# Column pairs in 4 KB runs, six squares of the matrix held in SBUF and turned in place, and another start and last bank, in a one-core graph kernel

**Trace summary.** The page is one execution under the profiler, slowest core; times in us unless marked ns, Lnnn a source line. Parts: engine busy times, 40 slices in busy tenths (PEclk is TensorE's granted clock), DMA queues, the critical chain, the costliest instruction groups (busy, mean ns, idle before and its releaser), DMA issues.

```text
span 1041.8 us, 11917 instructions
## 1 busy us (share of the span) xinstructions
PE 927.4 (89%) x4290; PEld 457.8 (44%) x4290; DVE 485.1 (47%) x1313; ACT 261.8 (25%) x709; POOL 74.6 (7%) x88
## 2 busy tenths in 40 slices
PE   5999999998999999898788899999999999999600
PEld 4565665665665434333223353444444444334300
DVE  6786856666531535435256433342124211455545
ACT  3676655554544412211000130000000000000000
POOL 4000000000000000000000010111102200000173
PEclk9999999999999999999999999999999999999855
DMA  9999999999999999999999999999989998995012
GB/s 308 398 417 419 420 421 420 422 422 420 423 420 403 375 393 400 408 412 391 387 387 406 409 418 421 421 388 348 349 294 361 368 353 318 372 422 211 17 37 44
DMA packets 99599, 375.64 MB, mean 361 GB/s; under 512 B 19344, under 2 KB 19408, under 8 KB 71760
## 3 DMA queue, kind: packets, MB, share of 16 engines
q1 hardware_dynamic: 86352, 297.81, 73.7%
q10 hardware_dynamic: 9216, 67.11, 15.3%
q0 software_dynamic: 3968, 9.90, 2.9%
HBM read 305.59 MB, written 69.21 MB: 360 GB/s over the span
## 4 chain that ended last, share of the span: by engine, by line
PE 77%; DMA 13%; POOL 3%; DVE 3%; issue 3%; ACT 0%; SPq 0%; POOLq 0%; DVEq 0%; ACTq 0%
PE pe_far L776 28%; PE pe_near L779 18%; DMA arena<-in_adj_dram 13%; PE pe_turn L749 10%; PE pe_rows L857 4%; POOL vectors L722 3%; PE pe_more L749 3%; PE pe_far L779 2%; PE pe_far L821 2%; PE pe_more L821 2%; PE pe_turn L801 2%; PE pe_near L801 2%; PE pe_flip L850 1%; PE pe_rows L1026 1%; PE pe_turn L938 1%
## 5 line engine op out<-in xcount | busy, mean ns | idle before, releaser
L776 PE MATMUL pe_far<-arena,vectors 128*128 128x512 f32 x672 | 296.9, 595 | 0.6 <-DVE vectors L1580 0.5
L779 PE MATMUL pe_near<-arena,vectors 128*64 128x512 f32 x880 | 212.3, 608 | 7.6 <-ACT half_sums L1135 5.0
L776 PEld LDWEIGHTS pe_far<-arena,vectors 128*128 128x128 f32 x672 | 124.9, 191 | 143.3 <-issue 142.3
L1313 DVE MAX8 top<-arena 128x8 f32<-128x512 f32 x256 | 158.3, 681 | 61.7 <-DMA arena<-in_adj_dram 58.4
L1110 ACT ACTIVATE arena<-pe_turn 128x512 f32<-128x512 f32 x240 | 137.1, 595 | 138.2 <-PE pe_turn L749 137.0
L749 PE MATMUL pe_turn<-ident,arena 128*128 128x128 f32 x960 | 124.6, 281 | 16.9 <-issue 9.6
L749 PEld LDWEIGHTS pe_turn<-ident,arena 128*128 128x128 f32 x960 | 109.3, 144 | 59.0 <-issue 47.6
L779 PEld LDWEIGHTS pe_near<-arena,vectors 128*64 128x64 f32 x880 | 56.1, 137 | 111.2 <-issue 84.0
L712 POOL DMA_INDIRECT pulled_sums<-in_adj_dram,cut_no_u x32 | 30.5, 952 | 793.0 <-DVE vectors L1305 586.6
L1567 DVE TENSOR_TENSOR sums<-pe_far,sums 64x512 f32<-64x512 f32 x14 | 9.6, 683 | 150.4 <-PE pe_far L776 150.4
L833 PE MATMUL pe_turn<-arena,vectors 128*64 128x512 f32 x224 | 54.0, 603 | 14.0 <-DMA arena<-in_adj_dram 13.9
(11 more groups left out here) (180 smaller groups left out, 679.5 us busy)
## 6 DMA issues: line engine op xcount, KB each, us to landing
arena<-turned_scratch SPq DMA_DIRECT2D x153, 1024.0 KB, 10.2
arena<-in_adj_dram SPq DMA_DIRECT2D x128, 1024.0 KB, 18.3
turned_scratch<-arena ACTq DMA_DIRECT2D x64, 1024.0 KB, 8.4
vectors<-in_x_dram SPq DMA_DIRECT2D x8, 128.0 KB, 14.1
feats_scratch<-below SPq DMA_DIRECT2D x8, 128.0 KB, 3.0
out_dram<-shared SPq DMA_DIRECT2D x4, 256.0 KB, 2.6
pulled_sums<-in_adj_dram,cut_no_u POOLq DMA_INDIRECT x32, 7.9
vectors<-feats_scratch,neighbour_u POOLq DMA_INDIRECT x32, 2.4
```

Of the source, the lines that this page charges most:

```text
L776: ins = pe.matmul(bank[:, :], vectors[:, k * PB + b, slot:slot + 2, :].rearrange("p a f -> p (a f)"), tile, start=(first and b == 0), stop ...
L779: ins = pe.matmul(bank[side(b), :], vectors[:, k * PB + b, slot, :], tile, start=(first and b < 2), stop=(last and b >= 2))
L1313: ins = dve.max(top8[:, m, :], lying(square, m))
```

**Starting point.**

- median of 3 timed runs: 1041.7 us (1040.93 to 1042.49)
- profiled execution, its own time: 1043.66 us
- its span: 1041.8 us
- TensorE matmuls (PE): 927.4 us busy, 89%, 4290 instructions
- TensorE weight loads (PEld): 457.8 us, 44%
- VectorE (DVE): 485.1 us, 47%
- ScalarE (ACT): 261.8 us, 25%
- GpSimd (POOL): 74.6 us, 7%
- HBM read / written: 305.59 MB / 69.21 MB, 360 GB/s over the span
- loads of 1 MB from `adj`: 128
- loads of 1 MB from `turned_scratch`: 153
- writes of 1 MB to `turned_scratch`: 64
- chain that ended last: PE 77%, DMA 13%, POOL 3%, DVE 3%, issue 3%

**Task.**

```python
# layer 0: two hops, each needs adj @ x
for k in range(2):
    x = tanh(concatenate([adj @ x, x], axis=1) @ W[k])
# layer 1: GCN, needs the column sums of adj and adj.T @ z
deg = adj.sum(axis=0) + 1.0
dinv = rsqrt(deg)
z = dinv[:, None] * (x @ W)
out = relu(dinv[:, None] * (adj.T @ z + z) + b)
# layer 2: Chebyshev, three products with adj
terms = [x, L @ x]
for _ in range(2, 4):
    terms.append(2.0 * (L @ terms[-1]) - terms[-2])
out = einsum('kni,kio->no', stack(terms), weight)
# layer 3: attention over the rows of A = adj, 8 heads of 8
scores = leaky_relu(a_self.T[:, :, None] + a_neigh.T[:, None, :], 0.2)
scores = scores + (-1e10 * (1.0 - A))[None]
out = relu(softmax(scores) @ feats + bias)
```

**Change tried.**

- **Pairs everywhere in the pulls.** The squares that the second hop turns again are now chosen by pairs of columns (`AGAIN`), and they and all pulls are loaded as halves of pairs, in runs of 4 KB. The pull by column works on pairs of column panels too, from the last row panel upwards, and each pair ends in one bank.
- **Six places held.** Six squares (panels 0 and 1 against 2, 3 and 4) are swapped in place instead of the seven of panel 0. Their turned form isn't written in the first hop. The three squares of panel 0 and the three of panel 1 lie in six places; after the swap each of these six is written to a second DRAM tensor (`swapped_scratch`), and the second Chebyshev product reads them from there.
- **Start.** The first square comes as four loads of 128 rows with a semaphore each, and its transposes go in that order; the first four squares of the first hop are single loads (two before); the small weights are loaded only after the fourth load, and VectorE prepares them four scans later.
- **Last bank.** The features of the last panel of the third product go to `pe_turn[0]` and no longer wait for `pe_rows`.
- The order of `pulled_rows`, belows and norms around the pulls changes (`Y2_ORDER`, panel 7 last), and the first guess of the inverse root takes one VectorE instruction in place of two.

```diff
+AGAIN = {0: (2, 3), 1: (2, 3), 2: (3,), 3: (3,)}
 def is_early(i, k):
-    return i > 3 or (k - i) % 2 == 0
+    return k // 2 not in AGAIN.get(i, ())
...
 def is_kept(stage, i, k):
-    return k < i or is_early(i, k) if stage == HOP1 else not is_early(i, k)
+    if stage == HOP1:
+        return k < i and not is_swapped(k, i) or k >= i and is_early(i, k)
+    return not is_early(i, k)
+
+HELD_TO = 5
+
+def is_swapped(k, r):
+    return k < 2 and 1 < r < HELD_TO
...
-def column_pulls(k):
-    return [(COLUMN, k, r) for r in range(k + 1, PANELS)]
+def column_pulls(c):
+    return [(COLUMN, c, r) for r in range(PANELS - 1, 2 * c + 1, -1)]
...
-    seq += column_pulls(6) + column_pulls(5) + column_pulls(4) + pulls(ROW_ORDER[HOP2][-1])
-    seq += column_pulls(3) + column_pulls(2) + column_pulls(1) + belows(6) + belows(5) + belows(4)
-    seq += column_pulls(0) + belows(3) + belows(2) + belows(1) + belows(0)
+    seq += column_pulls(2) + column_pulls(1)[:-1] + pulls(ROW_ORDER[HOP2][-1]) + column_pulls(1)[-1:]
+    seq += column_pulls(0) + belows(6) + belows(5) + belows(4) + belows(3) + belows(2) + belows(1) + belows(0)
...
+WEIGHTS_AFTER = 4
...
 def is_paired(stage, i, k):
-    return stage == HOP1 and (i > 0 or k > 1)
+    return stage == HOP1 and (i > 0 or k > 3) or stage == HOP2 and is_again(i, k)
+
+SWAPS = [(1, 2), (1, 3), (0, 2), (0, 3), (1, 4), (0, 4)]
+Y2_ORDER = (6, 5, 4, 3, 2, 1, 0, 7)
...
     if is_paired(*item):
-        return [(HOP1, i, c // 2, half) for half in range(2)]
+        return halves(HOP1 if stage == HOP1 else PULL, i, c // 2)
     if stage == PULL:
-        return [(HOP2 if is_again(i, k) else PULL, i, k) for k in pair(i, c)]
+        return halves(PULL, i, c)
+    if stage == COLUMN:
+        return halves(COLUMN, c, i)
+    if stage == CHEB2 and c < i and is_swapped(c, i):
+        return halves(CHEB2, i, c // 2)
     if stage == BELOW:
-        return [(BELOW, i, r) if i else (COLUMN, i, r) for r in pair(i + 1, c)]
+        return [load for r in pair(i + 1, c)
+                for load in (halves(COLUMN, r, i // 2) if is_swapped(i, r) else [(BELOW, i, r)])]
     return [item]
+
+def halves(stage, i, c):
+    return [(stage, i, c, half) for half in range(2)]
...
+        def feats_bank(i):
+            if i == ROW_ORDER[CHEB3][-1]:
+                return pe_turn[0][:, :].rearrange("p (b n) -> p b n", b=PB)
+            return pe_rows
...
+                if gone[0] == COLUMN and gone[2] == 0 and is_swapped(0, gone[1]):
+                    sp.wait_ge(swapped_stored[gone[1]], 32)
...
+                    if stage == CHEB2:
+                        sp.wait_ge(swapped_stored[i], 32)
+                        sp.dma_start(arena[:, SLOT[square] * TILE:(SLOT[square] + 1) * TILE], swapped_dram[i, half])\
+                            .then_inc(loaded[SLOT[square]], 16)
+                        return
...
-            load(LOAD_LIST[0])
+            def load_first():
+                s = SLOT[LOAD_LIST[0]]
+                for m in range(PB):
+                    signal = first_loaded[m] if m < PB - 1 else loaded[s]
+                    sp.dma_start(slot_of(s)[:, m, :], adj[m * P:(m + 1) * P, 0:PANEL]).then_inc(signal, 16)
+            load_first()
...
+            behind = LOAD_LIST[WEIGHTS_AFTER - 1]
+            pool.wait_ge(loaded[SLOT[behind]], 16 * LOADS[behind])
             for source, w, k in wb_loads:
...
-            def pull_column(k):
-                pe.wait_ge(evacuated, PB * len(TURN_LIST))
-                need(pe, column_taken, PANELS - 2 - k - 1)
-                for square in column_pulls(k):
-                    r = square[2]
-                    have(square)
+            def pull_column(items):
+                for item in items:
+                    _, c, r = item
+                    if r == PANELS - 1:
+                        pe.wait_ge(evacuated, PB * len(TURN_LIST))
+                        if c == 0:
+                            pe.wait_ge(column_taken, 1)
+                    for load in loads_of(item):
+                        have(load)
                     for m in range(PB):
-                        ins = pe.matmul(bank_of(square)[side(m), :], z[:, r * PB + m, :], slot_of(SLOT[square])[:, m, :],
-                                        start=(r == k + 1 and m < 2), stop=(r == PANELS - 1 and m >= 2))
+                        for k in pair(0, c):
+                            ins = pe.matmul(bank_of(item)[side(k), :], z[:, r * PB + m, :], lying((COLUMN, r, k), m),
+                                            start=(r == PANELS - 1 and m == 0), stop=(r == 2 * c + 2 and m == PB - 1))
                     ins.then_inc(pulled, 1)
...
+            for n, (k, r) in enumerate(SWAPS):
+                act.wait_ge(swapped, PB * (n + 1))
                 for b in range(PB):
-                    act.activation(slot_of(SLOT[COLUMN, 0, r])[:, b, :], swap_bank(b)[:, :], ACT.Copy)\
-                        .then_inc(swapped_back, 1)
+                    act.activation(lying((COLUMN, r, k), b), swap_bank(b)[:, :], ACT.Copy).then_inc(swapped_back, 1)
+                if k == 0:
+                    act.wait_ge(swapped_back, PB * (n + 1))
+                    for half in range(2):
+                        at = SLOT[COLUMN, r, 0, half] * TILE
+                        act.dma_start(swapped_dram[r, half], arena[:, at:at + TILE]).then_inc(swapped_stored[r], 16)
```

More of the change, by code:

```diff
@@ L44 @@
 W_H1A, W_H1X, W_H2A, W_H2X, W_GCN, W_C0, W_C1, W_C2, W_C3, W_GAT = range(10)
-S_H1, S_H2, S_GCN, S_ONE, S_C3 = range(5)
+S_H1, S_H2, S_ONE, S_C3 = range(4)
 S_EVEN, S_ODD, S_C2 = range(3)
@@ L169 @@
 TURN_NO = {s: n for n, s in enumerate(TURN_LIST)}
+WEIGHTS_AFTER = 4
 SCAN_NO = {s: n for n, s in enumerate(squares(HOP1))}
 def last_scan(load):
-    if len(load) == 4:
+    if len(load) == 4 and load[0] == HOP1:
         return max(SCAN_NO[HOP1, load[1], k] for k in (2 * load[2], 2 * load[2] + 1))
@@ L326, in bank_order @@
     rows.append(("hop2", ROW_ORDER[HOP2][-1]))
-    rows += [("pulled", k) for k in range(PANELS - 1, -1, -1)]
+    rows += [("pulled", k) for k in Y2_ORDER]
     for i in ROW_ORDER[CHEB1]:
@@ L442, in build @@
         stored = [sem(f"stored{s}") for s in range(TILES)]
+        first_loaded = [sem(f"first_loaded{m}") for m in range(PB - 1)]
         x_loaded = [sem(f"x_loaded{i}") for i in range(PANELS)]
@@ L460, in build @@
         swapped_back = sem("swapped_back")
+        swapped_stored = [sem(f"swapped_stored{r}") for r in range(PANELS)]
         summed = sem("summed")
@@ L545, in lying @@
         def lying(square, m):
-            if not is_paired(*square):
+            stage, i, k = square
+            if (stage, i, k) in SLOT:
                 return slot_of(SLOT[square])[:, m, :]
-            _, i, k = square
-            start = SLOT[HOP1, i, k // 2, m // 2] * TILE + (2 * (m % 2) + k % 2) * PANEL
+            start = SLOT[PULL if stage == HOP2 else stage, i, k // 2, m // 2] * TILE + (2 * (m % 2) + k % 2) * PANEL
             return arena[:, start:start + PANEL]
@@ L555, in tile_of, with turned_block @@
             return slot_of(RING + tile_slot(square) if square in TURN_NO else SLOT[square])
+        def turned_block(square, b):
+            return tile_of(square)[:, b, :] if square in TURN_NO else lying(square, b)
         def sums_of(stage, i):
@@ L637, in load @@
                 if len(square) == 4:
-                    _, i, c, half = square
+                    stage, i, c, half = square
+                    if stage == CHEB2:
[3 more added lines that the diff above has]
+                        return
                     rows, two = i * PANEL + half * (PANEL // 2), 2 * PANEL
@@ L735, in have, with turn_first @@
                     pe.wait_ge(loaded[SLOT[square]], 16 * LOADS[square])
+            def turn_first(square):
+                for m in range(PB):
+                    if m < PB - 1:
+                        pe.wait_ge(first_loaded[m], 16)
+                    else:
+                        have(square)
+                    for b in range(PB):
+                        ins = pe.transpose(turn_bank(b)[:, m * P:(m + 1) * P],
+                                           lying(square, m)[:, b * P:(b + 1) * P], ident[:, :])
+                        if m == PB - 1:
+                            ins.then_inc(turned, 1)
             def turn(place):
@@ L742, in turn @@
                 n = TURN_NO[square]
+                if n == 0:
+                    turn_first(square)
+                    return
                 for load in loads_of(square):
@@ L754, in await_tile @@
                 if square not in TURN_NO:
-                    have(square)
+                    for load in loads_of(square):
+                        have(load)
                 else:
@@ L773, in multiply @@
                         await_tile(square, b + 1)
-                    tile = tile_of(square)[:, b, :]
+                    tile = turned_block(square, b)
                     if both:
@@ L795, in multiply_below @@
```

(85 more changed lines are left out.)

104 lines of the change are left out of this document (46 added, 58 removed).

**After the run.** Change in run time: -0.54%.

The changed kernel takes 1036.28 us (median of 16 runs, 1033.44 to 1040.28) against 1042.12 us for the kernel before (16 runs, 1039.68 to 1046.39): a ratio of 0.9946, 95% interval 0.9937 to 0.9956. That is 5.8 us less; 18 us less had been forecast.

What follows compares the result with a forecast made beforehand. Up to about 676 us TensorE and DMA were both taken as nearly full, with the DMA bounding the pulls. Terms 6 + 3 + 10 + 2 + 3 - 6 = 18 us off 1041.7 gave 1024 us, range 1011 to 1035.

Steps and rivals of the forecast that it cites:

- The start: Kernel start: four single loads take away the 5.1 us gap before the third square and most slow transposes; 6 us gained.
- The first hop: First hop: loses six writes of 1 MB, so it is left to TensorE; 3 of its 4.6 idle us gained.
- The pulls and belows: Pulls and belows, bounded by the DMA: 10 us gained by 4 KB runs, 2 by one swap less, 6 lost to writes.
- 10 us gained by longer runs: Pulls: the same 64 MB in 4 KB runs go from 399 to 420 GB/s, 234 to 222 us; 10 taken.
- 2 by one swap less: Swaps of squares: one swap less gains 2 us.
- 6 lost by the moved writes: Belows: six 1 MB writes and one load, 17 us of full DMA; products behind need less DMA, so 6 us charged.
- the 420 GB/s of the forecast: Pulls: the DMA rate if 4 KB runs reach the first hop's rate, against 399 GB/s in 2 KB runs.
- The end: Kernel end: the last bank's wait of 3.5 us goes; 3 us gained.
- The strongest way to the other side: Six held places leave too few; pulls stay at 399 GB/s, 17 us fall on the path: 1048 us; slower had chance 0.05.

**Why the prediction was wrong.**

The direction was right and the size was not: 18 us less were forecast, with at least 6.7 in the range, and 5.8 us less were measured. The traces are compared at three places: the start of the first product of two panels (A), the first pull (B) and the first such product of the first Chebyshev stage (C).

**The start, forecast as 6 us gained: A came 5.5 us later in the trace. This is the step that failed.** By the traces it is 11.5 us of a miss of 12. The main cause is that the first squares were sped up while the DMA was full, and that small weights and writes were put ahead of the next ones: by the medians the new start gained nothing (1036.3 us with it, 1035.9 with the start of before and all else changed), where 6 us had been forecast. The forecast took away a wait of 5.1 us that TensorE had before the third square, and didn't ask where the bytes would come from: in that wait the DMA was full (share 1.04, 412 GB/s), and cutting a load in pieces moves no byte sooner for the squares behind. Four single loads did bring the third square at 15.4 us instead of 22.1, and TensorE ran through four squares, only to stand idle for 13.4 us before the fifth (turned at 36.3 us instead of 32.4) and come back at the lower clock (12 transposes in 2.79 us). In the first 36 us 7.8 MB were loaded instead of 9.5, and 3.2 MB written instead of 1.9. Taken apart:

- **The new start by itself** gained 1.3 us at A, not 6: with the start of before A was at 87.5 us, with the new start at 86.2.
- **The small weights** were put behind the fourth load, where nothing had been fetched ahead, and the forecast had not priced this move. Asked for behind the eighth load instead, the kernel reached A 4.2 us earlier (82.0 us) and took 1033.4 us against 1036.3. That is 5.5 us earlier than A with the start of before and the same pairs, so by these traces it was the place of the weights that kept the new start from what was hoped of it; the medians say 2.5 us (1033.4 and 1035.9), with intervals that overlap. From 28 to 32 us 60 packets with 0.05 MB took 43.3% of 16 engines, the loads 30.7%, and a quarter of the engines' time was idle while the fifth square had long been asked for. Why the loads did not fill it was not found.
- **The choice of pairs** put writes into the start. The squares that the second hop turns again were chosen by pairs, and by the same rule the first hop now writes its first four squares to DRAM, where it wrote every other one. With the start of before this put A at 87.5 us against 80.7; with another pair chosen it came back to 82.1. The forecast counted the writes of the first hop (six fewer) and did not ask when they fall. With the new start it was the same in kind: with another pair chosen 2.1 MB instead of 3.1 were written from 16 to 36 us, and A came at 84.2 us instead of 86.2 and, in a second trace of the same start, 85.5. That the writes come early at all is the new start's doing: from 16 to 24 us they took 64% and 48% of the DMA time in these two traces, and 31% with the start of before, whichever pairs were chosen.

At the end of the kernel the medians show two things: the new start as it stands gained nothing, and the place of the weights cost 2.9 us, with intervals that don't overlap. In both kernels with another pair the traces gained 2.0 and 5.4 us at A, and the medians did not move beyond their intervals (1036.5 and 1035.0 us), so how far the choice of pairs reaches the end stays open. Weights behind the eighth load together with another pair were not tried.

**The first hop, forecast as 3 us gained for six writes of 1 MB less: near.** A to B went from 283.4 to 278.7 us, 4.7 us less; the two waits that before had there (1.6 us at 177 and 2.9 us at 249) are gone. With the six writes put back alone the kernel took 1038.2 us, 2 us more, with overlapping intervals.

**The pulls and belows, forecast as 10 us gained by longer runs, 2 by one swap less, 6 lost by the moved writes, 6 gained in sum: near in sum, the terms not shown apart.** B to C went from 285.3 to 281.0 us, 4.3 us less. That the DMA bounds there was right: TensorE had 10.8 us less to do and idled 6.4 us more. The rate rose, but not to the 420 GB/s of the forecast: from 390 to 650 us it was 417 instead of 404, 3% of 260 us or 8 us. From 312 to 390 us the DMA fell to a share of 0.92 and 356 GB/s where it had 1.00 and 390; there SyncE waited for places and for one store (15.1 us, 8.4 before). By the lists of both kernels eight halves of pairs are kept for the pulls at that time where seven squares were, which may be the reason; it was not tried. The reason given for charging only 6 us for the writes, that the products behind need less DMA, is borne out: from 680 to 760 us the rate rose from 367 and 346 GB/s to 422 and 420, with TensorE busy 40.0 of 40 us in each half of it, before and after.

**The end, forecast as 3 us gained: right.** The wait before the last features went from 3.5 to 0.6 us. C to the end was 392.4 us in the one trace of before and 385.7 to 390.9 us in the seven kernels that have the change, 389.1 us in the mean, 3.3 us less. The profiled execution of after is the lowest of the seven, and so its trace flatters the change.

With this mean for the end, the four make 5.5 - 4.7 - 4.3 - 3.3 = 6.8 us less by the traces, against 5.8 measured. The strongest way to the other side, that too few places would keep the pulls at 399 GB/s, did not come about after 390 us. Its 1048 us don't follow from its terms either: with 17 us on the path and the gains of start and end eaten, 1041.7 becomes 1059. The slowness that did come was at the start, which was not among the risks named.

**What to carry to other kernels.**

A wait at a full DMA is not cured by cutting loads in pieces. When the first squares arrive sooner, ask at once what the next one waits for: an engine that runs ahead sends its writes ahead too (here 48 to 64% of the DMA time from 16 to 24 us instead of 31%), and they take their share from the loads that it needs next. A rule that picks which work is kept also sets when it is written; list the writes of the first stage in order before counting them. Small strided or broadcast loads belong where enough squares are already fetched, here behind the eighth and not the fourth.

**What the runs showed of the hardware.**

The same 384 packets of small weights (0.46 MB) took 72 us of one DMA engine's time when asked for behind the fourth load, 37 us behind the eighth, and 45 us at the very start in before (17.7% of 16 engines from 0 to 16 us). In the worst 4 us, sixty of them took as much DMA time as would have moved some 0.7 MB of the matrix (43% of 4 us at about 410 GB/s). The Trainium skill, page "DMA: Bandwidth & Descriptors", section "Why small descriptors are slow (HBM only)", gives 27% of overhead for a descriptor of 256 bytes. The packets here hold 1.2 KB on average (0.46 MB / 384), so no run here shows that figure; a fixed overhead doesn't account for a cost that changes by a factor of two with the place of the same packets, and here the measurement decides.

The wait of 2.2 us before a projection, at about 926 us in these traces, is followed by the full clock in one execution and by the lower one in another. After, then the kernel with the weights later; the second row of each is the next features:

```profile
928.39 1.08 PE L940 MATMUL pe_rows<-stack,sums 128*128 128x64 f32 x8 [2.16 <-issue]
...
936.84 1.12 PE L1111 MATMUL pe_rows<-gat_w,flipped_y 128*128 128x80 f32 x8 [0.52 <-DVE spare L1689]
```

```profile
924.44 1.84 PE L940 MATMUL pe_rows<-stack,sums 128*128 128x64 f32 x8 [2.17 <-issue]
...
936.20 1.12 PE L1111 MATMUL pe_rows<-gat_w,flipped_y 128*128 128x80 f32 x8 [0.52 <-DVE spare L1689]
```

From the first row to the second it is 8.45 us in the one and 11.76 us in the other: 3.3 us for the same work after the same wait, the projection at 1.84 us instead of 1.08. It cost the kernel with the later weights most of what its start had won in that execution. In the seven traces with the change this stretch took 8.45 us twice, 10.1 us twice and 11.7 to 11.8 us three times, and the three long ones are those with the earliest A (82.0, 82.1 and 84.2 us). So a gain of a few us at the start can be hidden in a single trace's span. Whether an earlier start makes the slow case more likely can't be told from one trace of each kernel.
